# A graph network on one core: where three batches of edgeless nodes are computed

## The edit

`STEP["d5"]` goes from one to two groups of four edge tiles to a batch, and `STEP["d6a"]` from one group without a batch to two groups with one. d5 then has four batches (three in steps and one beside its last tile) instead of seven, and d6a three, none beside its last tile. The rest of the diff gives d6a's engines their node rounds, lets the last tile of a phase go without a batch, and writes out SyncE's steps of d6a one by one, so that it can tell the last batch of all.

```diff
-    STEP = {"src": (1, 2), "d0": (1, 2), "d1": (2, 1), "d2": (2, 1), "d3": (2, 1), "d4": (2, 1), "d5": (1, 1),
-            "d6a": (1, 0), "d6b": (1, 0)}
+    STEP = {"src": (1, 2), "d0": (1, 2), "d1": (2, 1), "d2": (2, 1), "d3": (2, 1), "d4": (2, 1), "d5": (2, 1),
+            "d6a": (2, 1), "d6b": (1, 0)}
+    last_batches = lambda ph: min(STEP[ph][1], 0 if ph == "d6a" else 1)
...
-        n += (TE - 1) // (fours * B) * batches + 1
+        n += (TE - 1) // (fours * B) * batches + last_batches(ph)
...
             if last:
-                batches = min(batches, 1)
+                batches = last_batches(ph)
...
-            each_step(pe, "d6a", d6a)
+            each_step(pe, "d6a", d6a, nodes_of("d6a"))
...
-            each_step(act, "d6a", d6a, fresh=fresh)
+            each_step(act, "d6a", d6a, nodes_of("d6a"), fresh=fresh)
...
-            each_step(dve, "d6a", d6a, peel=True)
+            each_step(dve, "d6a", d6a, nodes_of("d6a"), peel=True)
...
-                with sp.Fori(fours * B if peel else 0, TE - 2 * fours * B, fours * B) as t:
-                    step(t)
+                if batches and not last_batches(ph):
+                    for t in range(0, TE - 1 - fours * B, fours * B):
+                        step(t)
+                else:
+                    with sp.Fori(fours * B if peel else 0, TE - 2 * fours * B, fours * B) as t:
+                        step(t)
                 step(TE - 1 - fours * B)
-                if batches:
+                if last_batches(ph):
                     next_nodes(ph, (TE - 1, 0))
```

## The computation

```python
x = _layernorm(x + _L0_gnn_ref(x, ...))   # attention over the edges into a node
x = _layernorm(x + _L1_gnn_ref(x, ...))   # three rounds: mean of neighbours, matrix, norm, relu
x = _layernorm(x + _L2_gnn_ref(x, ...))   # two rounds: messages summed, then a gated recurrent cell
x = _layernorm(x + _L3_gnn_ref(x, ...))   # an edge network of two layers, mean of messages, nodes @ Wn
return x
```

## Baseline

| | |
|---|---|
| time, median of 3 runs | 5134.31 us (5127.63 to 5134.77) |
| the profiled execution: time, span | 5124.1 us, 5121.9 us |
| TensorE (PE) busy | 4031.7 us, 79% |
| VectorE (DVE) busy | 3142.5 us, 61% |
| ScalarE (ACT) busy | 2653.9 us, 52% |
| GpSimd (POOL) busy | 2482.7 us, 48% |
| d5 (gathers from 3821.8 us on) | 3822 to 4500 us: PE busy 582.57 of 678 us |
| d6a (gathers from 4503.4 us on) | 4503 to 4810 us: PE busy 207.07, POOL 205.19 of 307 us |
| d6b | 4810 to 5122 us: PE busy 96.82, POOL 212.75 of 312 us |

### One profiled run, no edit

One profiled execution on the slowest core, in us unless ns is written; L12 is line 12 of the kernel. 1 busy time (PEld: TensorE's weight loads), 2 busy tenths in 40 slices (PEclk: granted clock), 3 DMA queues, 4 the chain that ended last, 5 costly groups with the idle time before them and its releaser, 6 DMA issues.

```text
span 5121.9 us, 54524 instructions
## 1 busy us (share of the span) xinstructions
PE 4031.7 (79%) x11433; PEld 1917.7 (37%) x11433; DVE 3142.5 (61%) x4618; ACT 2653.9 (52%) x3950; POOL 2482.7 (48%) x2768
## 2 busy tenths in 40 slices
PE   4888898897787787767878889878888888876531
PEld 2434444443333333323434334334443333433431
DVE  3766676666777777766757767656555666641231
ACT  2666666665566566554445556544444555532200
POOL 5243342425777666107747566354413333067576
PEclk9999999999898998988989999989999999987765
DMA  4211111112232332228936535433322332234431
GB/s 56 49 61 46 56 52 46 56 41 60 61 79 54 80 77 51 65 59 129 154 85 177 141 112 166 119 80 106 85 78 69 98 91 70 64 91 110 143 101 44
DMA packets 615016, 430.37 MB, mean 84 GB/s; under 512 B 429039, under 2 KB 431769, under 8 KB 614839
## 3 DMA queue, kind: packets, MB, share of 16 engines
q1 hardware_dynamic: 462409, 360.73, 23.5%
q0 software_dynamic: 76800, 64.99, 7.6%
q10 hardware_dynamic: 75650, 3.08, 1.5%
HBM read 252.17 MB, written 180.01 MB: 84 GB/s over the span
## 4 chain that ended last, share of the span: by engine, by line
PE 52%; issue 14%; POOL 12%; DVE 12%; ACT 7%; DMA 1%; SPq 1%; POOLq 0%; DVEq 0%; ACTq 0%
PE PA L491 21%; PE PB L482 13%; PE PB L491 7%; POOL rows L1630 6%; PE PA L515 4%; POOL rows L1689 3%; POOL out L1702 3%; PE PA L461 2%; DVE R L1037 2%; PE PB L476 1%; ACT L709 1%; DVE Z L986 1%; ACT R L718 1%; ACT R L720 1%; PE PA L468 1%
## 5 line engine op out<-in xcount | busy, mean ns | idle before, releaser
L1630 POOL DMA_INDIRECT rows<-table,gi x1000 | 980.6, 981 | 382.8 <-issue 280.5
L482 PE MATMUL PB<-R,mean_block 128*128 128x512 f32 x1726 | 900.5, 637 | 123.7 <-ACT R L718 108.3
L718 ACT ACTIVATE R<-PA,bcent 128x512 f32<-128x512 f32 x863 | 582.8, 687 | 668.4 <-PE PA L491 649.1
L720 ACT ACTIVATE R<-PB,eps 128x512 f32<-128x512 f32 x863 | 593.2, 687 | 332.9 <-PE PB L482 332.9
L1630 POOL DMA_INDIRECT rows<-in_x,gi x600 | 599.6, 999 | 212.6 <-issue 170.7
L986 DVE SCALAR_TENSOR_TENSOR X<-PA,bcent,R 128x512 f32<-128x512 f32 x419 | 310.8, 749 | 480.3 <-ACT R L720 469.9
L491 PE MATMUL PA<-Y,wcentred 128*128 128x512 f32 x888 | 479.7, 641 | 116.7 <-DVE Y L1029 103.9
L482 PEld LDWEIGHTS PB<-R,mean_block 128*128 128x128 f32 x1726 | 290.7, 196 | 715.2 <-issue 531.8
L986 DVE SCALAR_TENSOR_TENSOR Z<-PA,bcent,R 128x512 f32<-128x512 f32 x444 | 331.2, 746 | 299.8 <-ACT R L720 298.9
L1037 DVE SCALAR_TENSOR_TENSOR R<-PA,bias,R 128x512 f32<-128x512 f32 x296 | 220.6, 750 | 439.3 <-PE PA L515 305.9
L1582 POOL COPY gi<-src_slot 128x8 int32 (+1 forms) x125 | 30.2, 242 | 883.6 <-PE PA L468 407.5
(11 more groups left out here) (248 smaller groups left out, 7149.7 us busy)
## 6 DMA issues: line engine op xcount, KB each, us to landing
SAME<-same_d SPq DMA_DIRECT2D x175, 256.5 KB
table<-rows_o SPq DMA_DIRECT2D x150, 256.0 KB
table<-rows_o SPq DMA_DIRECT2D x300, 128.0 KB
X<-state SPq DMA_DIRECT2D x150, 256.0 KB
DEG<-inv_degree_d SPq DMA_DIRECT2D x100, 256.0 KB
rows<-in_x SPq DMA_DIRECT2D x98, 256.0 KB
out<-rows_o SPq DMA_DIRECT2D x98, 256.0 KB, 2.6
state<-X SPq DMA_DIRECT2D x75, 256.0 KB
```

The lines of the kernel that those rows point to most:

```text
L482: mm(PB[b][:, :], mean_block[:, :], R[b][:, :], start=True, stop=True)\
L718: lambda b: fn(R[b][:, :], PA[b][:, :], ACT.Square, bias=bcent[:, c:c + 1]))
L720: lambda b: fn(R[b][:, :], PB[b][:, :], ACT.Abs_reciprocal_sqrt, bias=eps[:, :]))
L1630: g.indirect_dma_start(to[b][:, c * D:c * D + D], None, from_, column_of(gi[b], 8 * k + j))\
```

## A guess before measuring

TensorE was taken to bound d5 and GpSimd's issue of gathers d6a; -125 us in d5 and +45 us in d6a summed to -80 us, giving 5,055 us, range 5,025 to 5,088.

## Measured

Change in run time: -1.2%.

The changed kernel took 5066.61 us (median of 4 runs, 5062.64 to 5079.7) beside 5132.1 us for the kernel before (median of 4 runs; 5133.2 us in 13 further runs taken with the experiments); the ratio is 0.9878, 95% interval 0.9858 to 0.9898. That is 65 us less; the profiled executions' spans differ by 59.0 us (5121.9 and 5062.9).

What follows compares the result with a forecast made beforehand.

Steps and rivals of the forecast that it cites:

- The price of d5: d5, TensorE the limit: a step of eight tiles with one batch takes 155 to 160 us instead of 198.
- the term of 125: d5's part of the sum, -125 us: three steps give back 115 to 130 us, all on the path.
- the old share: TensorE's busy share of d4 and d5, 0.85 to 0.88, used to turn 136 us of TensorE into step time.
- The gathers' pace: d6a: GpSimd's pace should not suffer beside a batch; d1 issues 91 instructions in 110 us, d6a 74 in 90.
- The price in d6a: d6a: TensorE needs 91 us, at a share of 0.87 a step takes 105 us against 89; three cost about 45.
- The sum: Whole kernel: -125 us from d5 plus 45 us in d6a, d6b unchanged, makes -80 us.
- The way to end slower: d6a: node stores in SyncE's queue hold back loads, rounds wait, step over 135 us, giving 5,150 us; slower 0.04.
- the last batch was stored in time: End of d6a: node stores must be over before the last scatter, but the last batch ends before the last message.

## Review

### Why the prediction was right, and where its terms were off

**The main cause.** Three batches were moved from a phase in which TensorE set the pace to one in which GpSimd's issue of gathers did, and TensorE there had idle time and ran at a lower granted clock. In d5 a batch cost 31 us (681.5 to 588.7 us for three); in d6a and the way from its last gather to the first scatter of d6b it costs 9 to 11 us. Leaving the three batches out of d5 without computing them anywhere took the kernel to 5040.8 us from 5133.2; computing them in d6a brought it back up only to 5066.6. Of eight d6a tiles' 88.5 us TensorE had been idle 31, and another 11.6 came from the clock: the same 192 matmuls or so were busy 57.65 us at a granted clock of 0.77, and 46.1 us at 1.00 once the waits for gathers were short (half the gathers left out). 46.1 and a batch's 37 make 83.1, which is what the changed kernel shows (83.11, 82.63). The room was 88.5 - 46.1, or 42 us, and a batch needs 37 of it. That a batch still cost 9 to 11 us is put down to the fixed order of the rounds, in which TensorE stood idle 11 of 94 us and had 21 us more to do after the last gather; this was not tested by itself.

That a kernel whose limiting engine changes from stretch to stretch may gain by interleaving those stretches is the advice of the Trainium skill, "Perfetto Trace Analysis", section "Optimization Strategy"; the measured 9 to 11 us against 31 us agree with it here.

**The price of d5, mis-sized.** The prediction took 37 us of TensorE per batch and 136 us for a step of eight tiles with one batch; the trace has 136.9. But it then divided by the busy share of the steps before, 0.85 to 0.88, and got 155 to 160 us a step and 115 to 130 us in all. The share fell to 0.82: a step took 167.8 us and d5 gave back 93 us. A batch beside eight tiles fills fewer of the edge rounds' waits than a batch beside four. TensorE's longest waits in one d5 step of the changed kernel (3909.5 to 4077.3 us; what waited, for whom: us in total, times, longest):

```profile
PE PA L492 <- DVE EF L1097: 10.0, 2, 9.1
PE PB L483 <- ACT R L719: 9.7, 5, 2.8
PE PA L492 <- DVE Y L1060: 7.0, 2, 6.1
```

and the same in the two d5 steps of the kernel before that cover as many tiles (3968.3 to 4166.9 us):

```profile
PE PB L482 <- ACT R L718: 12.0, 6, 2.8
PE PA L491 <- DVE EF L1096: 8.1, 4, 2.3
...
PE PA L491 <- DVE Y L1059: 1.8, 2, 0.9
```

TensorE now stands once for 9.1 us for VectorE's scan (EF) and once for 6.1 us for VectorE's sum of state and input (Y), where it had stood for 2.3 and 0.9 us at most. The granted clock suffers as well (0.92 in this step, 0.97 in the two before): a pair of matmuls right after the 9.1 us wait, and such a pair some 5 us later, in TensorE's timeline (start, duration, line, operation):

```profile
3999.56 2.07 PE L492 MATMUL PA<-AG,wraw 128*128 128x512 f32 x2 [9.10 <-DVE EF L1097]
...
4005.02 1.02 PE L492 MATMUL PA<-W,wraw 128*128 128x512 f32 x2
```

The shortfall of some 32 us against the term of 125 has two parts. With the longer steps alone, all seven batches kept in d5, the kernel took 5147.3 us, 14 us more than before (6 to 25 by the interval). With three batches left out of these longer steps and computed nowhere it took 5040.8 us, 106.5 us less again: 35.5 us a batch, about the 37 us of TensorE that it needs, and not the 42 that come of dividing by the old share. So by these medians some 14 us belong to the longer step and some 18 to the division.

**The gathers' pace: right.** The prediction held that the gathers would go on as fast beside a batch. From the first gather to the 25th tile's, d6a went from 270.9 to 281.0 us. But this number alone would mislead: the gathers run ahead of TensorE through four buffers and no longer stand in the chain that ended last, of which they were 63.5% in d6a before, and most of the price (23 of 33 us) shows only after the last gather, as TensorE works off what is left. Leaving out half of d6a's gathers settled it: that took the kernel before from 5133.2 to 5046.6 us, and the changed kernel, at 5073.6 beside 5066.6 us, gained nothing by it.

**The price in d6a, mis-sized the other way.** The prediction had 52 us for the edge work of eight tiles at a higher clock, 91 with the batch, 105 us a step and 45 us in all. Measured were 46.1, 83.1, 94 us and 33 us: the clock rose further than assumed (1.00, not 0.95), the share of 0.87 held (83 of 94 is 0.88), and the 33 us are 10 us from the first gather to the last tile's, some 3 us a step, and 23 us after it.

**The sum.** -125 + 45 = -80 became -93 + 33 = about -60 by the trace (the spans differ by 59.0) and -65 by the times. The direction and the range (5,025 to 5,088 us) held, and the mechanism was the forecast one; the first term was too large by 32 us and the second by 12, and they partly cancelled, which is luck. The terms are not quite what the prediction's own steps add up to either: 3 x (105 - 89) is 48 us, and 3 x (198 - 155 to 160) is 114 to 129, with its middle at 121. The way to end slower, loads held back by the node stores in SyncE's queue until a d6a step takes over 135 us, did not come: a step took 94 us. And as forecast, the last batch was stored in time: GpSimd's copy that waits for the node stores went at 4733.71 us, 8 us before the last message left (4741.64).

```profile
4733.71 0.19 POOL L1701 COPY gv<-put_row 128x8 int32<-128x8 int32 x1 [30.80 <-DMA out<-rows_o]
```

### What to carry to other kernels

Price moved work twice, at the place that it leaves and at the place that it enters, each by the limit of that stretch; an engine's idle time and its lower granted clock in the second are both room. Do not carry a busy share from one mix of work to another: with less filler the same dependent chain leaves longer gaps, and here work that was taken out gave back its own time on the engine (35.5 us for 37), not that time divided by the share. And when a producer runs ahead through a ring of buffers, its steady pace does not show that it is the limit; look at the chain that ended last, at what comes after its last item, or halve it and see whether the time follows.

### What the runs showed of the hardware

- The granted clock of TensorE in the same edge work went with the gaps between its pieces: 0.77 (a mean over both levels, 1.2 and 2.4 GHz) in the kernel before, 1.00 (2.4 GHz throughout) when either a batch filled the gaps or half the gathers were gone. The edge work of eight tiles kept TensorE busy 57.65 us and 46.1 us. What the engine did before the clock fell is in its waits of the kernel before, from 4530 to 4790 us (us in total, times, longest):

```profile
PE PA L468 <- DMA rows<-table,gi: 58.8, 10, 8.7
```

  It stood idle for up to 8.7 us for a gather. The Trainium skill, "TensorE: Matmul & The Clock Gate", section "HAM oscillation — how this bites in real kernels", describes a kernel whose waits for loads let the clock fall again and again; the 0.77 and the 1.00 here agree with it.
- d6a's edge products took less of TensorE than their count suggests. They contract over 64 rows, partitions 0 to 63 into PA and 64 to 127 into PB, and the timeline of TensorE in the changed kernel (start, duration, line, operation) has both going at once:

```profile
4666.29 0.59 PE L676 MATMUL PA<-EF,w3e 64*128 64x512 f32 x1
4666.40 0.59 PE L675 MATMUL PB<-Y,w3d 64*128 64x512 f32 x1
4666.72 0.59 PE L676 MATMUL PA<-EF,w3e 64*128 64x512 f32 x1
4666.83 0.59 PE L675 MATMUL PB<-Y,w3d 64*128 64x512 f32 x1
```

  Each stream issues a matmul every 0.43 us, 0.11 us apart, so two such products take the time of one. A count of eight products a tile at 0.86 us each would give eight tiles 8 x 8 x 0.86 = 55 us before any transpose, where 46.1 us were measured with the transposes.
